# One exponential for both heads of a pair, or one for each head, in a causal attention

### Which function is being tuned?

```python
sim = jnp.einsum('bhid,bhjd->bhij', q, k)
sim = jnp.where(causal_mask, mask_value, sim)
e = jnp.exp(sim - m)
num = jnp.einsum('bhij,bhjd->bhid', e, v)
den = jnp.sum(e, axis=-1, keepdims=True) + eps
out = num / den
```

### What was edited?

The exp of each pair is split in two, one of 1024 columns for each side, each with its own buffers and its own names to wait for; the PV matmuls of a side and the memsets of a side go by that side's names alone. The same 4096 columns of memory are used, cut in four buffers instead of two. The order of the matmuls in PE's program is as before.

```diff
--- before.py
+++ after.py
@@ -507,9 +507,9 @@
                 in_=wo_d[dc * 128:(dc + 1) * 128, :])
         B.emit("G", ld, dma="g_wa", writes=(f"wo.{dc}", "wslot"), tag=f"ld_wo{dc}")
 
-    PTW2 = [ar[:, o_xbfc + j * 2048: o_xbfc + (j + 1) * 2048] for j in range(2)]
-    PTK2 = [("xbfc.0", "xbfc.1", "xbfc.2", "xbfc.3"),
-            ("xbfc.4", "xbfc.5", "xbfc.6", "xbfc.7")]
+    PTW = [ar[:, o_xbfc + i * 1024: o_xbfc + (i + 1) * 1024] for i in range(4)]
+    PTK = [("xbfc.0", "xbfc.1"), ("xbfc.2", "xbfc.3"),
+           ("xbfc.4", "xbfc.5"), ("xbfc.6", "xbfc.7")]
     PARDEN = ctx["SCR01"]
     RDENB = ctx["RDENB"]
     ROW_AB, ROW_BB = ctx["ROW_AB"], ctx["ROW_BB"]
@@ -577,35 +577,36 @@
                     if r > 0:
                         zss[0].append((u, r))
                         zss[1].append((u, r))
-            pt2 = PTW2[p % 2]
-            ptk2 = PTK2[p % 2]
-
-            def ex(eng, pt2=pt2):
-                return eng.activation(out=pt2[:, 0:2048],
-                                      in_=bank(0, 0, 2048), func=AF.Exp)
-            B.emit("S", ex, reads=("ps0", "ps1", "ps2", "ps3"), writes=ptk2,
-                   tag=f"exp.{tc}.{hp}.{p}")
             for side in range(2):
+                h, sb, nb = HP[side]
+                bkeys = (f"ps{sb}", f"ps{sb + 1}")
+                pt = PTW[side * 2 + (p % 2)]
+                ptk = PTK[side * 2 + (p % 2)]
+
+                def ex(eng, sb=sb, pt=pt):
+                    return eng.activation(out=pt[:, 0:1024],
+                                          in_=bank(sb, 0, 1024), func=AF.Exp)
+                B.emit("S", ex, reads=bkeys, writes=ptk,
+                       tag=f"exp.{tc}.{hp}.{side}.{p}")
                 for (u, r) in zss[side]:
-                    B.emit("V", lambda eng, pt2=pt2, side=side, u=u, r=r: eng.memset(
-                        pt2[:, side * 1024 + u * 512:side * 1024 + u * 512 + r * 128],
-                        0.0),
-                        writes=ptk2, tag=f"ptz.{tc}.{hp}.{side}.{p}.{u}")
+                    B.emit("V", lambda eng, pt=pt, u=u, r=r: eng.memset(
+                        pt[:, u * 512:u * 512 + r * 128], 0.0),
+                        writes=ptk, tag=f"ptz.{tc}.{hp}.{side}.{p}.{u}")
 
         def pvst(p, side):
             h, sb, nb = HP[side]
-            pt2 = PTW2[p % 2]
-            ptk2 = PTK2[p % 2]
+            pt = PTW[side * 2 + (p % 2)]
+            ptk = PTK[side * 2 + (p % 2)]
             for u in range(2):
                 tj = 2 * p + u
 
-                def pv(eng, tj=tj, h=h, pt2=pt2, side=side, u=u, nb=nb,
-                       first=(tj == 0), last=(tj == ntj - 1)):
-                    return eng.matmul(
-                        out=bank(nb, 0, 512, 0, 65), lhsT=v_t(tj, h),
-                        rhs=pt2[:, side * 1024 + u * 512:side * 1024 + (u + 1) * 512],
-                        start=first, stop=last)
-                B.emit("T", pv, reads=(f"v.{tj}",) + ptk2,
+                def pv(eng, tj=tj, h=h, pt=pt, u=u, nb=nb, first=(tj == 0),
+                       last=(tj == ntj - 1)):
+                    return eng.matmul(out=bank(nb, 0, 512, 0, 65),
+                                      lhsT=v_t(tj, h),
+                                      rhs=pt[:, u * 512:(u + 1) * 512],
+                                      start=first, stop=last)
+                B.emit("T", pv, reads=(f"v.{tj}",) + ptk,
                        writes=(f"ps{nb}",), tag=f"pv.{tc}.{h}.{tj}")
 
         stage2(0)
```

### What did one profiled run look like?

How to read it: one execution, slowest core, us unless ns; L and a number is a source line. 1 busy time by engine, 2 the same in 40 slices (tenths; PEclk the granted TensorE clock), 3 DMA queues, 4 the chain that set the end, 5 groups by cost and what they waited for, 6 DMA issues and landing times.

```text
span 4745.8 us, 43199 instructions; the slowest of 8 cores (4727.7 to 4745.8 us)
## 1 busy us (share of the span) xinstructions
PE 3067.4 (65%) x11488; PEld 1063.2 (22%) x11488; DVE 1514.5 (32%) x3019; ACT 1009.3 (21%) x1049; POOL 408.8 (9%) x449
## 2 busy tenths in 40 slices
PE   3546565565516667777579689366677775785796
PEld 1211111121101222222124234122222221231342
DVE  1222321212124444444511321144444444124313
ACT  0022324434402122222111110012222221111111
POOL 0000000000003210000011010123000000211110
PEclk9856677787757765555689799677555556896897
DMA  4100000000040020000156063200200011643452
GB/s 113 26 11 0 0 1 0 0 0 0 0 113 3 18 23 1 1 1 1 25 63 56 1 56 27 45 18 1 23 1 1 1 18 20 67 43 67 40 54 60
DMA packets 212862, 118.12 MB, mean 25 GB/s; under 512 B 186364, under 2 KB 188668, under 8 KB 210576
## 3 DMA queue, kind: packets, MB, share of 16 engines
q0 software_dynamic: 203120, 81.52, 15.7%
q1 hardware_dynamic: 9504, 33.85, 2.2%
HBM read 171.25 MB, written 16.78 MB: 40 GB/s over the span
## 4 chain that ended last, share of the span: by engine, by line
PE 48%; ACT 17%; DVE 15%; DMA 10%; issue 9%; DVEq 1%; ACTq 0%; POOLq 0%; POOL 0%; SPq 0%
PE PS L1421 6%; ACT AR L584 6%; PE PS L1381 5%; PE PS L1390 5%; DMA AR<-fw 5%; ACT AR L1106 4%; PE PS L866 3%; PE PS L1008 3%; DMA AR<-fqkv 3%; PE PS L559 3%; PE PS L652 2%; PE PS L1097 2%; PE PS L920 2%; DVE AR L1116 1%; PE PS L1083 1%
## 5 line engine op out<-in xcount | busy, mean ns | idle before, releaser
L1381 PE MATMUL PS<-AR 128*128 128x512 bf16 (+1 forms) x1408 | 555.1, 394 | 165.4 <-DVE AR L1404 83.7
L1390 PE MATMUL PS<-AR 128*128 128x512 bf16 (+1 forms) x1408 | 553.8, 393 | 0.0
L1106 ACT ACTIVATE AR<-PS 128x1024 bf16<-128x1024 f32 x224 | 229.6, 1025 | 743.0 <-PE PS L1097 534.0
L584 ACT ACTIVATE AR<-PS 128x2048 bf16<-128x2048 f32 x160 | 300.4, 1878 | 348.4 <-PE PS L559 225.5
L1404 DVE SCALAR_TENSOR_TENSOR AR<-PS,FBIA,AR 128x512 bf16<-128x512 f32 (+1 forms) x176 | 132.1, 751 | 627.7 <-PE PS L1390 302.4
L1421 PE MATMUL PS<-AR 128*128 128x512 bf16 (+1 forms) x1408 | 321.7, 383 | 5.5 <-ACT AR L1397 3.7
L1139 PE MATMUL PS<-AR 128*65 128x512 bf16 x448 | 234.2, 625 | 101.0 <-DVE AR L1122 78.8
L866 PE MATMUL PS<-AR 128*128 128x512 bf16 x512 | 164.1, 493 | 187.9 <-DMA AR<-fqkv 163.5
L559 PE MATMUL PS<-AR 64*128 64x512 bf16 x640 | 155.1, 485 | 200.9 <-ACT AR L584 159.1
L604 PE MATMUL PS<-AR 128*65 128x512 bf16 x640 | 216.1, 471 | 101.0 <-DVE AR L590 101.0
L1397 ACT ACTIVATE AR<-PS,FBIA 128x512 bf16<-128x512 f32 (+1 forms) x176 | 121.1, 688 | 604.7 <-PE PS L1390 399.2
(11 more groups left out here) (163 smaller groups left out, 3389.5 us busy)
## 6 DMA issues: line engine op xcount, KB each, us to landing
AR<-fw POOLq DMA_DIRECT2D x210, 256.0 KB, 4.5
XT<-xt SPq DMA_DIRECT2D x8, 1024.0 KB, 22.5
xin_spill<-XT SPq DMA_DIRECT2D x8, 1024.0 KB, 16.5
AR<-rot SPq DMA_DIRECT2D x16, 512.0 KB, 4.0
XT<-xin_spill POOLq DMA_DIRECT2D x32, 256.0 KB, 4.0
out_xt<-XT SPq DMA_DIRECT2D x32, 256.0 KB, 2.3
AR<-wkvT POOLq DMA_DIRECT2D x8, 512.0 KB, 5.1
AR<-fqkv POOLq DMA_DIRECT2D x16, 256.0 KB, 4.7
```

The lines of the kernel that those rows point to most:

```text
L584: return eng.activation(out=pt2[:, 0:2048], in_=bank(0, 0, 2048), func=AF.Exp)
L1106: return eng.activation(out=pt[:, 0:1024], in_=bank(2, 0, 1024), func=AF.Exp)
L1381: return eng.matmul(out=bank(ch, 0, 512, 0, hcs), lhsT=w[:, 0:hcs], rhs=h2n_t(dc)[:, ch * 512:(ch + 1) * 512], start=(dc == 0), stop=(dc = ...
L1390: return eng.matmul(out=bank(2 + ch, 0, 512, 0, hcs), lhsT=w[:, 0:hcs], rhs=h2n_t(dc)[:, ch * 512:(ch + 1) * 512], start=(dc == 0), stop=( ...
```

### What were the times without the change?

| what | value |
|---|---|
| time, median of 2 runs | 4773.85 us (4739.59 to 4808.11) |
| the profiled execution's own time | 4747.72 us |
| its span on the slowest core | 4745.8 us |
| spans of the 8 cores | 4727.7 to 4745.8 us |
| mean granted TensorE clock, share of full speed | 0.710 to 0.717 |
| busy over the span: PE, VectorE (DVE), ScalarE (ACT) | 65%, 32%, 21% |
| first and last start of the exps of this attention | 275.0 us, 1271.7 us |
| L584, the exp, share of the chain that ended last | 6% |
| L559, the score matmuls, share of that chain | 3% |

### What happened to the run time?

Change in run time: -1.7%.

The changed kernel takes 4686.19 us in the median of 11 runs, the kernel before 4745.69 us in the median of 10. The ratio is 0.983, 95% interval 0.980 to 0.987: about 80 us less. In some executions one die ran at a lower granted clock, and the ratio leaves out those that this made over 1% longer, while the medians hold them and so differ by 59.5 us only. The lowest times differ by 83.2 us.

A forecast was written before the change was run, and what follows sets the result against it. In the causal attention, 160 exps and the PE take turns, each waiting for the other. Tails 54 us, steps 25 us and head-pair starts 5 us sum to 84 us off the 4745 us span: 4660 us, range 4600 to 4715 us.

The forecast's parts named there:

- The tails: Last pair of each head pair: side 0's memsets and PV overlap side 1's exp and memsets; 1.69 us less, 32 times, 54 us.
- The steps between pairs: 128 steps between pairs: side 0's first score matmul moves under side 1's exp; about 0.2 us in the mean, 25 us.
- The forecast's gain of 0.30 us: Steps between pairs, matmuls at 0.15 us: 0.30 us gained against 0.22 us added, a gain of 0.08 us.
- The second exp: Each pair: two 128x1024 exps at 1.025 us plus some 0.05 us for issue, so 0.22 us more.
- 4.03 us going to 3.78 us: Steps between pairs, matmuls at 0.47 us: PE is never idle and a step falls from about 4.03 to 3.78 us.
- The start of a head pair: First exp of a head pair starts a matmul earlier: 5 us.
- The way to the other side: PE queue's fixed side order prevents overlap: 160 times 0.25 us added, 4785 us; no chance of its own given.

### Why was the prediction right in sum, and where its terms were off?

The main cause: in the kernel before, a head pair ended with one exp over both heads, then four memsets, then four PV matmuls, strictly one after the other. This tail, from the start of the last exp to the start of the next instruction behind the head pair, took 5.80 us in the mean (185.6 us over 32). With a separate exp and separate waits for each head, the memsets of the first head run under the exp of the second and its PV under the second's memsets, and the tail takes 3.91 us: 60.6 of the 83.6 us that the attention lost. A kernel with separate waits and one exp gained 28.5 us there; one with two exps and joint waits gained nothing there and lost 2.0 us. With the memsets left out of both kernels the change was worth 34.3 us, not 83.6 us. Of the rest, the steps from one pair to the next gave 13.6 us and the starts of the next head pair 9.7 us; two exps with joint waits alone gave 14.2 and 7.4 us there.

**The sum.** Forecast were 84 us less, 4660 us; the attention lost 83.6 us, and the whole kernel came to 0.983 of the one before, where 4660 of 4745 us is 0.982. That the sum fits so well is partly luck: the tails came out 6.6 us above their term, the starts 4.7 us above, the steps 11.4 us below.

**The tails: forecast 54 us, measured 60.6 us.** The forecast had side 0's memsets under side 1's exp and side 0's PV under side 1's memsets. That order came about; the size was 1.89 us for each tail instead of 1.69. The forecast took all PV of the tail at the half clock, 0.47 us each. Tails of before came mostly at two lengths, 5.25 us with PE at the full clock and 6.12 us at half; of after at 3.82 and 4.27 us. The gain is 1.43 us at the full level and 1.85 us at half, so weighted by the shares of before (a third at the full level) that is 1.7 us, what was forecast. What it left out is that the change also moves tails from one level to the other: before, 10.6 of 32 were within 0.3 us of the shortest, after 27.5 (means of the 8 cores). The tails stand above their shortest form by 0.55 us in the mean before (5.80 less 5.25) and by 0.09 us after. By this estimate 0.46 times 32, about 15 us of the 60.6, goes with the clock, and 1.43 times 32, about 46 us, is the shorter chain of work itself.

**The steps between pairs: forecast 25 us, measured 13.6 us.** This is the term that failed. The forecast took about 0.2 us in the mean for each of the 128 steps. The 72 steps off the diagonal gave the 13.6 us, 0.19 us each. The 56 steps on the diagonal, with mask matmuls among their scores, gave nothing: they sum to 192.0 us before and after. There the first exp of a pair still waits for all matmuls but the last mask matmul, so the idle time of ScalarE fell by 0.08 us only (1.39 to 1.31 at the full clock); the second exp costs 0.06 us, and a step went from 3.27 to 3.25 us. The forecast's gain of 0.30 us went by a row of a step off the diagonal.

Off the diagonal, where the mean was about right, two prices were off in opposite ways:
- The second exp was priced at 0.22 us for each pair; two of 1024 columns take 1.94 us in the trace against 1.88 us for one of 2048, so 0.06 us. The forecast added two single durations of 1.025 us and 0.05 us for issue; no run shows such a gap between the two, which overlap back to back, 1.94 us against twice 1.022. The Trainium skill, "ScalarE: Activation LUTs", section "What ACT_TABLE_LOAD costs", says that back-to-back ACTIVATEs overlap by about 93 ns; the trace agrees, with 0.10 us.
- The matmuls were priced one after another. But the score matmuls of the two heads contract over 64 rows each, one on partitions 0 to 63, the other on 64 to 127, and the rows show them overlapping: at the full clock one alone took 0.37 us and two, one of each head, 0.39 us, and four took 0.61 us, while four PV took 1.05 us; at half clock four took 1.04 against 1.92 us. The Trainium skill, "TensorEngine Tiling (Array Packing)", section "Key Properties", says that different tiles, parts of the array tied to their own partitions, can execute matmuls in parallel; these rows fit that. So one taken out of four shortens the way little: the changed kernel has one alone (0.37 us) and three after it (0.59 us), and the idle time of ScalarE fell by 0.23 us (0.88 to 0.65), not 0.30. At the full clock the step gains 0.17 us, more than the 0.08 forecast. At the half clock the forecast had 4.03 us going to 3.78 us, with eight matmuls at 0.47 us; the step off the diagonal below is 3.18 us in fact (1107.30 to 1110.48), and its four scores took 1.04 us, not 1.89.

The timeline of the kernel before shows PV and scores at the full clock:

```profile
1121.74 1.05 PE L604 MATMUL PS<-AR 128*65 128x512 bf16 x4
...
1124.51 0.39 PE L559 MATMUL PS<-AR 64*128 64x512 bf16 x2
```

and the first step of a head pair at half clock, scores, PV and exp:

```profile
1106.19 1.01 PE L559 MATMUL PS<-AR 64*128 64x512 bf16 x3 [1.06 <-DVE AR L641]
1107.30 1.88 ACT L584 ACTIVATE AR<-PS 128x2048 bf16<-128x2048 f32 x1 [4.42 <-PE PS L559]
...
1109.32 1.04 PE L559 MATMUL PS<-AR 64*128 64x512 bf16 x4 [2.12 <-ACT AR L584]
...
1110.29 1.92 PE L604 MATMUL PS<-AR 128*65 128x512 bf16 x4
1110.48 1.88 ACT L584 ACTIVATE AR<-PS 128x2048 bf16<-128x2048 f32 x1 [1.30 <-PE PS L559]
```

That of core 5 of the kernel after shows the same, with the step behind it:

```profile
1001.12 1.01 PE L559 MATMUL PS<-AR 64*128 64x512 bf16 x3 [1.06 <-DVE AR L642]
1001.83 1.94 ACT L587 ACTIVATE AR<-PS 128x1024 bf16<-128x1024 f32 x2 [4.03 <-PE PS L559]
...
1004.63 1.94 ACT L587 ACTIVATE AR<-PS 128x1024 bf16<-128x1024 f32 x2 [0.86 <-PE PS L559]
...
1004.85 1.92 PE L605 MATMUL PS<-AR 128*65 128x512 bf16 x4
...
1006.70 1.03 PE L559 MATMUL PS<-AR 64*128 64x512 bf16 x4
...
1007.83 1.02 ACT L587 ACTIVATE AR<-PS 128x1024 bf16<-128x1024 f32 x1 [1.27 <-PE PS L559]
```

The first step of a head pair has no PV ahead of its scores. There the changed kernel gains most: 2.80 us from 1001.83 to 1004.63, against 3.18 us. These 24 first steps gave 8.7 of the 13.6 us. In the second step PE goes from PV at half clock to the next scores without a wait, so there PE sets the step: the next exp starts at 1007.83, 3.20 us after the one before, where that step mostly took 3.18 us in the kernel before as well. The 48 later steps together gave 5.0 us, at the full clock.

**The start of a head pair: forecast 5 us, measured 9.7 us.** The first exp no longer waits for the last score matmul, and starts 0.35 us earlier in the mean (9.7 over 28). The forecast took 5 us over 32 starts, 0.16 us each, the spacing at the full clock. In the rows above PE is at half clock there, and the exp starts 0.71 us after the three scores do (1001.12 to 1001.83), not 1.11 us (1106.19 to 1107.30). Of the 9.7 us two exps with joint waits gave 7.4; why the other 2.3 us came only with both halves of the change is open.

**The way to the other side**, 4785 us if the fixed order of the matmuls let no overlap come about, did not occur: at full clock side 0's next score matmul starts 0.15 us after its own exp has ended, under the other one. (That figure took 0.25 us for each of 160 pairs; with the forecast's own 0.22 us it is 4780 us.)

### What carries over to other kernels?

When one instruction covers two independent halves, ask first what hangs on it at the end of the loop, not in its steady state: here 32 tails gave over four times what 128 steps did. Cutting the instruction and cutting what waits for it are two changes, and only both together gave the overlap; one at a time they earned 45.9 us, together 83.6. Price matmuls and ScalarE instructions from rows that show them back to back (the duration of a group of four), not from single ones. And price each kind of step by itself: here a mean of 0.2 us was right for 72 steps and wrong for the 56 with a mask.

### What did the runs show of the hardware?

In the kernel before, the wait ahead of the last PV matmuls went with a second cost, a lower clock. Stretches of the kernel before, core 5, over one tail (the exp, the memsets, the PV; each line has the stretch, its length, busy time of PE, weight loads, VectorE, ScalarE and GpSimd, then the granted clock):

```profile
1128.48:1130.36 1.88, 0.77 (x4) 0.18 (x2) 0.00 (x0) 1.88 (x1) 0.00 (x0) 1.00 0.00 0
1130.36:1132.60 2.24, 0.00 (x0) 0.01 (x1) 1.30 (x4) 0.00 (x1) 0.00 (x0) 0.71 0.00 0
1132.60:1134.50 1.90, 1.88 (x4) 0.53 (x4) 0.00 (x0) 0.00 (x0) 0.00 (x0) 0.50 0.00 0
```

and of the changed kernel, core 7, its exps and then its PV:

```profile
1090.70:1092.60 1.90, 0.82 (x4) 0.22 (x2) 0.47 (x2) 1.90 (x2) 0.00 (x0) 1.00 0.00 0
1092.60:1094.50 1.90, 1.18 (x4) 0.28 (x4) 0.83 (x3) 0.04 (x1) 0.00 (x0) 1.00 0.00 0
```

The clock fell to 0.50 (1.2 GHz) while PE was idle for 3.36 us, and four PV took 1.89 us; it stayed at 1.00 (2.4 GHz) over an idle time of 1.40 us, and twice two took 0.59 us. The Trainium skill, "TensorE: Matmul & The Clock Gate", section "What's actually happening", says that "the default state is throttled, and activity releases the throttle"; the granted clock in these stretches fits that.

The length of a tail goes with this clock: over the PV of all tails of the kernel before the granted clock was 0.98 in the mean where the tail was within 0.3 us of the shortest, and 0.52 in the others. Over six kernels (before and after, one with each half of the change alone, and before and after with the memsets left out) the number of such near-shortest tails, of 32, goes with the idle time ahead of the first PV:

| kernel | PE idle ahead of the first PV in a tail, median | tails near their shortest, of 32 |
|---|---|---|
| before | 3.36 us | 10.6 |
| exp cut, waits joint | 3.37 us | 10.0 |
| waits cut, exp whole | 2.31 us | 12.4 |
| after | 1.40 us | 27.5 |
| before without memsets | 1.25 us | 28.1 |
| after without memsets | 0.35 us | 27.8 |

(Counts are means of the 8 cores.) Idle time alone does not settle it: outside the first chunk the kernel before had 3.36 us ahead of short and long tails alike. In the changed kernel 28 of the 36 longer tails of all cores were in the first chunk, where head pairs have two pairs only, and PE was idle there for 0.50 us. So that the shorter wait keeps the clock up is what the table suggests, not what a run has shown alone.
